# Two attention blocks in one kernel: first loads in another order, one bound from two products, the 64-row projections side by side, and joint statistics

### Which function is being tuned?

```
h = group_norm(x)                       # 32 groups, gamma, beta
q, k, v = conv1x1(h) with wq, wk, wv    # 256 -> 256
w = softmax(q^T k / 16)                 # 1024 x 1024
x1 = x + conv1x1(w v, wo)
att = fa fa^T                           # fa = x1 as 256 x 1024, channel attention
E = softmax(max(att) - att)
out_ch = beta * (E fa) + x1
fb, fc = conv1x1(x1) with wb, wc        # 256 -> 32
s = softmax(fb^T fc)                    # 1024 x 1024
out_pos = alpha * (fd s^T) + x1         # fd = conv1x1(x1) with wd, 256 -> 256
out = out_ch + out_pos
```

### What does the change do?

- **First loads.** gn_w and gn_b go first on ACT's queue, then wk and wq; wo and wv are issued by ACT only behind its step `wkA`. SP loads x of image 0 in four parts, then bq, and waits for the last part before it issues wd and the rest. Biases of wb and wc are loaded to all 128 partitions (four small loads for three).
- **G's bound from two products.** Before, wq's row sums were multiplied by the bound of the normalised input, bq was added, and TG was one product with abs(wk). Now TG is two products side by side, one with wq's row sums alone and one with abs(bq), and `gs` multiplies and adds behind it. The step that waited for the bound (`rb`) becomes `qb` and `bb`, which need it no more.
- **FB and FC of both halves side by side.** The weights stand as 64 columns (wb, wc). FBC.b is one step of 12 matmuls; those of the first 512 pixels write PSUM rows 0 to 63, those of the second rows 64 to 127, in turn. ACT makes four copies for each half, DVE two low halves.
- **Joint statistics.** Images 1 to 3 share one MEAN, VAR, `spread`, `gvar`, `rstd`, affine step; one MX, `bnd` and `sF` serve all four images. All of `bn.1`, `bn.2`, `bn.3` so stand in the start.
- **Orders.** All five lists are written anew.

```diff
+GROUPED = slice(0, 1), slice(1, BATCH)
 PE_ORDER = """
-    BG MEAN.0 WO HX VAR.0 A TG W B G.0.0 MEAN.1 SV S0.0.0 S0.0.1 S0.0.2 S0.0.3 G.0.1 V.0.0 VAR.1 S0.0.4 S0.0.5 V.0.1
+    HX MEAN.0 BG VAR.0 WO TG A B G.0.0 W S0.0.0 SV MEAN.1 S0.0.1 S0.0.2 S0.0.3 G.0.1 V.0.1 VAR.1 S0.0.4 S0.0.5 V.0.0
...
 ACT_ORDER = """
-    hWO wkA wqA x0h.0.0 x0h.0.1 x0h.1.0 hA hW1 x0h.1.1 cB hG.0.0 hB exp0.0.0 exp0.0.1 a0.0.0 a0.0.1 exp0.0.2 hG.0.1
+    wkA wqA x0h.0.0 hWO hA x0h.0.1 x0h.1.0 cB x0h.1.1 hG.0.0 hW1 exp0.0.0 a0.0.0 hB exp0.0.1 a0.0.1 exp0.0.2 hG.0.1
...
 DVE_ORDER = """
-    hb bn.0 gb spread.0 hs gvar.0 rb st1.0 x0n.0.0 x0n.0.1 gs hw x0l.0.0 lA x0l.0.1 bn.1 x0n.1.0 cb x0n.1.1 aB
-    spread.1 lG.0.0 lS max0.0.0 max0.0.1 r0.0.0 max0.0.2 r0.0.1 b0.0.0 lB b0.0.1 max0.0.3 lG.0.1 r0.0.2 r0.0.3
+    hb bn.0.0 bn.0.1 hs spread.0 qb bb gb gvar.0 hw st1.0 gs x0n.0.0 x0n.0.1 x0n.1.0 x0l.0.0 lA x0l.0.1 bn.1 x0n.1.1
+    bn.2 lG.0.0 aB cb bn.3 max0.0.0 lS spread.1 r0.0.0 max0.0.1 max0.0.2 r0.0.1 b0.0.0 max0.0.3 lB b0.0.1 lG.0.1
...
             for m in range(CH):
-                sp.dma_start(xs[0][:, m, :], x_dram[0, :, m, :]).then_inc(x0_loaded[m], 16)
+                for h in range(CHUNKS):
+                    sp.dma_start(xs[0][:, m, cols(h, QC)], x_dram[0, :, m, cols(h, QC)]).then_inc(x0_loaded[m][h], 16)
+            load_v(BQ, bq, bq_loaded)
+            sp.wait_ge(x0_loaded[1][1], 16)
             load_w(wd_sb, wd, block1_loaded)
...
                 if name == "wkA":
                     act.wait_ge(wk_loaded, 16)
                     act.activation(abs_w[:, 0:CH, :], wk_sb, ACT.Abs).then_inc(wk_abs, 1)
+                    load_w(wo_sb, wo, wo_loaded)
+                    load_w(wv_sb, wv, wv_loaded)
...
                     for m in range(CH):
-                        last = pe.matmul(ps[:, 0:C], h_wide[:, m, :], abs_w[:, m, :], start=(m == 0), stop=(m == CH - 1))
+                    for w, wide in enumerate((h_wide, bq_wide)):
+                        for m in range(CH):
+                            last = pe.matmul(ps[:, w * C:(w + 1) * C], wide[:, m, :], abs_w[:, m, :], start=(m == 0),
+                                             stop=(m == CH - 1))
...
                 for k in range(CH):
-                    last = product(ps[0:3 * C8, 0:QC], both(bbc_w, every, k, every), x1_of(b, c, k, every),
-                                   k == 0, k == CH - 1)
+                    for n, (w, x) in enumerate(((0, 0), (0, 1), (1, 0))):
+                        for c in range(CHUNKS):
+                            last = pe.matmul(ps[c * 2 * C8:(c + 1) * 2 * C8, 0:QC], bbc_w[w][:, k, :],
+                                             x1_of(b, c, k, every)[x], start=(k == 0 and n == 0),
+                                             stop=(k == CH - 1 and n == 2))
...
+                    for parts, row, places in ((fb_parts, 2 * c, (0, 1)), (fc_parts, 2 * c + 1, (0, 2))):
+                        row = slice(row * C8, (row + 1) * C8)
+                        for place in places:
+                            last = high(parts[place * C8:(place + 1) * C8, half], ps[row, 0:QC],
+                                        scales[row, b, S_B:S_B + 1])
+                    last.then_inc(fbc_high, 1)
...
-                    pe.matmul(ps[:, 0:P], ones[:, :], x_diag[:, :], start=True, stop=True).then_inc(score_full[s], 1)
+                    pe.matmul(ps[:, 0:BATCH * P], ones_r[:, :], x_diag[:, :, :].rearrange("p b c -> p (b c)"), start=True, stop=True).then_inc(score_full[s], 1)
```

More of the change, by code:

```diff
@@ L32 @@
[L32 to L36, removed]
@@ L47 @@
[L47 to L51, removed]
@@ L233, in dual_attention_kernel @@
         turned = several("turned", CHUNKS)
-        x0_loaded, x_loaded = several("x0_loaded", CH), several("x_loaded", BATCH)
+        x0_loaded = [several(f"x0_loaded_{m}", CHUNKS) for m in range(CH)]
+        x_loaded = several("x_loaded", BATCH)
         out_stored = sem("out_stored")
@@ L511, in _ @@
                 elif name == "hFBC":
-                    s, ps = full(step[1:])
-                    half, b = cols(n[1], QC), n[0]
-                    high(fb_parts[0:2 * C8, half], ps[0:2 * C8, 0:QC], of_batch(b, S_B, rows=2 * C8))
-                    c_bias = scales[2 * C8:3 * C8, b, S_B:S_B + 1]
-                    high(fc_parts[0:C8, half], ps[2 * C8:3 * C8, 0:QC], c_bias)
-                    high(fc_parts[2 * C8:3 * C8, half], ps[2 * C8:3 * C8, 0:QC], c_bias)\
-                        .then_inc(score_staged[s], 1)
+                    b, c = n
+                    s, ps = full(f"FBC.{b}")
+                    half = cols(c, QC)
+                    for parts, row, places in ((fb_parts, 2 * c, (0, 1)), (fc_parts, 2 * c + 1, (0, 2))):
[4 more added lines that the diff above has]
+                    last.then_inc(fbc_high, 1)
                 elif name == "cA":
@@ L884, in _ @@
                 elif name == "lFBC":
-                    s, ps = staged(step[1:])
-                    half, b = cols(n[1], QC), n[0]
-                    low(fb_parts[2 * C8:3 * C8, half], ps[0:C8, 0:QC], fb_parts[0:C8, half],
-                        of_batch(b, S_B, rows=C8))
-                    low(fc_parts[C8:2 * C8, half], ps[2 * C8:3 * C8, 0:QC], fc_parts[2 * C8:3 * C8, half],
-                        scales[2 * C8:3 * C8, b, S_B:S_B + 1]).then_inc(score_done[s], 1)
+                    b, c = n
+                    s, ps = wait_full(f"FBC.{b}")
+                    half = cols(c, QC)
+                    dve.wait_ge(fbc_high, CHUNKS * b + c + 1)
+                    for parts, row, high_place, place in ((fb_parts, 2 * c, 0, 2), (fc_parts, 2 * c + 1, 0, 1)):
+                        row = slice(row * C8, (row + 1) * C8)
+                        last = low(parts[place * C8:(place + 1) * C8, half], ps[row, 0:QC],
+                                   parts[high_place * C8:(high_place + 1) * C8, half], scales[row, b, S_B:S_B + 1])
+                    last.then_inc(fbc_low if c == 0 else score_done[s], 1)
                 elif name == "sA":
```

343 lines of the change are left out of this document (188 added, 155 removed).

### Where does the old version spend its time?

The page is one execution under the profiler, slowest core; times in us unless marked ns, Lnnn a source line. Parts: engine busy times, 40 slices in busy tenths (PEclk is TensorE's granted clock), DMA queues, the critical chain, the costliest instruction groups (busy, mean ns, idle before and its releaser), DMA issues.

```text
span 412.5 us, 5690 instructions
## 1 busy us (share of the span) xinstructions
PE 391.2 (95%) x2018; PEld 204.4 (50%) x2018; DVE 303.0 (73%) x556; ACT 257.6 (62%) x384; POOL 49.1 (12%) x50
## 2 busy tenths in 40 slices
...
GB/s 233 206 102 2 102 104 102 103 87 137 84 88 82 99 131 113 52 203 118 87 128 132 75 70 94 79 135 65 147 102 154 71 120 107 163 154 102 209 250 51
DMA packets 155019, 47.89 MB, mean 116 GB/s; under 512 B 151600, under 2 KB 152944, under 8 KB 154992
## 3 DMA queue, kind: packets, MB, share of 16 engines
...
## 4 chain that ended last, share of the span: by engine, by line
PE 89%; DVE 5%; DMA 3%; issue 1%; POOL 1%; SPq 0%; POOLq 0%; DVEq 0%
PE sum_ps L954 15%; PE sum_ps L955 15%; PE sum_ps L956 15%; PE score_ps L954 12%; PE score_ps L955 12%; PE score_ps L956 12%; PE score_ps L1081 3%; PE score_ps L1102 3%; DMA vecs<-in_L_conv_gn_b_dram 2%; DMA land<-pieces 2%; DVE bn_raw L800 1%; PE score_ps L1111 1%; DVE pieces L572 1%; DVE xn L609 0%; DVE x L940 0%
## 5 line engine op out<-in xcount | busy, mean ns | idle before, releaser
L572 DVE SCALAR_TENSOR_TENSOR pieces<-exps,recip,pieces 128x1024 f16<-128x1024 f32 x64 | 85.7, 1343 | 22.2 <-ACT pieces L442 22.0
L442 ACT ACTIVATE pieces<-exps,recip 128x1024 f16<-128x1024 f32 x64 | 72.5, 1141 | 33.1 <-DVE recip L778 18.3
L770 DVE TENSOR_REDUCE negmax<-score_ps 128x1 f32<-128x1024 f32 x64 | 77.9, 1217 | 13.7 <-PE score_ps L956 9.6
L430 ACT ACTIVATE exps<-score_ps,negmax_s,block 128x1024 f32<-128x1024 f32 x32 | 38.4, 1199 | 27.8 <-DVE negmax_s L771 21.7
L430 ACT ACTIVATE exps<-score_ps,negmax_s,scales 128x1024 f32<-128x1024 f32 x32 | 38.4, 1199 | 24.5 <-DVE negmax_s L771 14.2
L954 PE MATMUL score_ps<-xn_h,g_h 128*128 128x512 f16 x128 | 49.0, 383 | 2.4 <-DVE g_l L569 2.4
L954 PE MATMUL sum_ps<-land,v_h 128*128 128x512 f16 x128 | 48.5, 379 | 1.2 <-DMA land<-pieces 1.1
L956 PE MATMUL score_ps<-xn_h,g_l 128*128 128x512 f16 x128 | 49.3, 385 | 0.0
L955 PE MATMUL score_ps<-xn_l,g_h 128*128 128x512 f16 x128 | 49.2, 385 | 0.0
L954 PE MATMUL sum_ps<-land,fd_h 128*128 128x512 f16 x128 | 48.5, 379 | 0.0
L956 PE MATMUL sum_ps<-land,v_l 128*128 128x512 f16 x128 | 48.5, 379 | 0.0
...
## 6 DMA issues: line engine op xcount, KB each, us to landing
...
land<-pieces SPq DMA_TRANSPOSE x64, 4.3
...
```

The costliest lines, as they stand in the source:

```text
L430: act.activation(exps[:, n % 2, :], score_ps[s][:, :], ACT.Exp, bias=negmax_s[:, at], scale=unit_of(use), accum_out=rowsum[:, at]).then_in ...
L442: act.activation(pieces[:, n % 2, 0, :], exps[:, n % 2, :], ACT.Copy, scale=recip[:, n % RING:n % RING + 1]).then_inc(high_piece, 1)
L572: return dve.scalar_tensor_tensor(dst, src, scale, high_part, ALU.mult, ALU.subtract)
L770: link(dve.tensor_reduce(negmax[:, at], ps[:, :], AX.X, ALU.max, negate=True))
```

### What were the times without the change?

| what | value |
|---|---|
| three runs | 414.27, 415.64, 415.68 us; median 415.64 |
| profiled execution, its own time | 414.23 us |
| its span, first to last instruction | 412.5 us |
| PE busy | 391.2 us (95%) |
| DVE, ACT, POOL busy | 303.0 (73%), 257.6 (62%), 49.1 (12%) us |
| mean granted TensorE clock | 0.993 of full |

### What did the forecast say?

Up to 30.45 us a chain of transfers, DVE and small matmuls sets the pace, then PE to 408 us. FBC 4.5, statistics 1.2 and start 1.3 sum to 7.0 us off 414.2, giving 407.2, put at 407.8; range 403.5 to 412.3.

### What happened to the run time?

Run time went down by 1.3%.

The changed kernel takes 410.38 us (median of 4 runs, 408.6 to 411.56), the kernel before beside it on the same chip 415.66 (414.27 to 416.35). The ratio is 0.9873, with a 95% interval of 0.9826 to 0.9921. The forecast was 407.8, the range 403.5 to 412.3. So the change makes the kernel 5.3 us faster, where 7.0 were forecast from a profiled execution of 414.2 (7.8 from the median of 415.64). The profiled execution of the changed kernel took 408.60 us, with a span of 406.1; before they were 414.23 and 412.5.

A forecast was written before the change was run, and what follows sets the result against it.

The forecast's parts named there:

- FBC: 4.5 forecast: FBC's matmuls in overlapping pairs save 5.2 us, less 0.7 for changes of array split; bounds 5.2 and -1.4.
- The pause that gave their bound: Weight loads paused 0.17 us at the 32-row transposes; eight such changes in FBC cost at most 1.4 us.
- The rival of serial halves: FBC's halves run one after another, mode changes on top: total gain 1.8 us, time 413.0; chance 0.13.
- efficiency of 0.79: FBC estimate from the skill page's 2.38 times for three products: 1.6 times for two, saving 3.9 us.
- The slower rival: S2.b.0 waits for fb and fc, whose chain takes 6.9 us; at 3 us per image, 420; chance 0.05.
- Statistics: 1.2 forecast: Removing MEAN.2, MEAN.3, VAR.2, VAR.3 and three MX from PE's stream saves 1.2 us; bounds 0.9 and 1.5.
- The start: 1.3 forecast: Earlier loads and new lists bring S0.0.1 forward; 1.3 us taken, bounds -2 and +3.5.
- the slow branch: S0.0.0 runs at the slow clock and ends 2.2 us later; S0.0.1 at 34.3 us, 0.6 us gained.
- the start gives nothing: A load (image 3, wo) lands late or PE stays slow for longer: 409.5 to 411; chance 0.13.
- the fast branch: S0.0.0 runs at full clock; S0.0.1 starts at 33.0 us, 1.9 us gained.
- the 1.1 us wait for land stays: From S0.0.1 to the first sum the list is unchanged, so PE's 1.1 us wait for land remains.
- The start's rival of full gain: Early image 0 and gn_b, S0.0.0 warm, or S0.0.1 not held: +2.2 us more, 405.5; chance 0.2.

The follow-up runs named there:

- 2: Changed kernel with a wait on PE between the six matmuls of one FBC half and the six of the other: 416.36 us, ratio 1.0032.
- Experiment 5: Changed kernel with MX.0 placed two steps of the sum O0.0.0 later on PE: 407.55 us, ratio 0.982.
- e7: The changed kernel run again unchanged, six runs, for its spread: 410.27 us, ratio 0.9881; its profiled execution had clock 1.0.
- 6: Experiment 5 plus unread filler matmuls on PE, 8 ahead of S0.0.0 and 7 behind MEAN.1: 407.69 us, ratio 0.9828.
- 10: As 8, with hw and x0n.1.0 moved on DVE from ahead of x0l.0.0 and lA to behind x0l.0.1: 406.53 us, ratio 0.9816.
- 8: As 6, plus unread small float32 matmuls, 12 ahead of HX and 8 ahead of MEAN.0: 406.73 us, ratio 0.9804.
- 12: As 10, with G's bound made from one product as before the change: 406.97 us, ratio 0.982.

### Why was the prediction right, point by point?

**What bounds.** Right. What was taken off PE behind 34 us came back in the time, and DVE's 8.0 us less and ACT's 4.8 us more did not.

**FBC: 4.5 forecast, 4.3 measured.** The halves run at the same time, six pairs in six pitches, and 2 shows from the other side that this overlap is all of the gain: without it the kernel is no faster than before. The ends were taken at 0.7 us and measure 4 x 0.21 = 0.85. The pause that gave their bound was a fair measure, at 0.09 and 0.11 for a change instead of 0.17. The rival of serial halves had leaned on the Trainium skill, TensorE: Matmul & The Clock Gate, Part 3 (what overlaps), by which only another row group lets weight loads overlap. Here both halves use the same rows, and 12 matmuls pass in 1.51 us: read as a rule on column halves it does not hold. The efficiency of 0.79 that the prediction worked out from that page would have given a saving of 3.9 us (an estimate from it); the trace has 4.3.

**The slower rival.** False: no wait of PE for `fb_parts` or `fc_parts`, in spite of a computed slack of 0.4 us. The cover was counted in PE's pitches, and it sufficed.

**Statistics: 1.2 forecast, 1.2 less 1.15.** The products removed were priced, the operation that feeds the remaining one was not. "The DVE work saved has no price, since DVE does not bound" was true of what was saved and was silent on when the joined product's inputs are ready: three of the four diagonals took 0.28 us each, and the fourth met a product on POOL and took 2.15. Experiment 5 hides half of that wait, worth 0.6 us. The 1.2 itself is 1.78 less 0.60 by PE's starts.

**The start: 1.3 forecast, 0.2 in this profile.** The chain was right in its links, with an error at its first one. gn_b was put at 4.5 us and came at 6.53, 5.2 us after its issue: a landing near the slow end of the earlier trace rows (5.3), not in the middle. The last part of image 0 was put at 6.7 us and landed at 8.6, 6.4 us after its issue, the slowest of the four loads:

```profile
DMA to landing us min/median/max: 2.8/4.8/6.4
```

So even with gn_b in time the last `bn` could not have ended before 9.2 (8.6 and a quarter of 2.46). As it was, `bn` ended at 9.98 and not at 8.1, and G.0.0 came at 20.88 instead of 19.9. `gs` waited for TG as foreseen. S0.0.0 came at 27.40 (26.8), S0.0.1 at 34.50, against 33.0 with S0.0.0 at full clock and 34.3 at the slow one. The prediction set these against 34.9, where S0.0.1 before started at 34.68, so its two gains of 1.9 and 0.6 us were really 1.7 and 0.4. The forecast took a value between these two; the first profile shows the slow branch, that of e7 the fast one (33.42, 1.3 us gained). The measured median of 410.38 lies where the rival *the start gives nothing* had put the time (409.5 to 411), but for neither of its reasons: no load held the start, and PE was at half clock for some 3.4 us by the granted clock from 28 to 34 us, as before the change (0.67 from 30 to 34 and 0.97 from 34 to 45 us, 3.3). The forecast's 1.3 us is what the fast branch gives. So the two-branch form of the estimate was right, and which branch comes is not a property of the program but of the execution. Image 3 was no issue: DVE has no wait for it. Nor did "the 1.1 us wait for land stays" hold; it went in both profiles of the changed kernel, and a wait for `land` of 0.5 us is back in 6 (at 156 us). Why it went was not traced.

**What would have to go for the full gain.** The start's rival of full gain (405.5) needed S0.0.1 unheld. Experiments 4, 10 and 11 say why it is not to be had by reordering: MEAN.1 later (4), less ahead of G.0.0 (10) and `bn` later (11) each move the same wait to the next place. DVE works for 9.97 of the 10 us from 20 to 30 us in e7's profile, and is itself the bound there. Loads alone (3) bring 1.3 us by their ratio (1 - 0.9969 of 415.3), though nothing at S0.0.0; where that arises was not traced.

**Outside the span.** The sum took the 1.7 us around the span as fixed. They are 2.5 in the changed kernel and in those of its variants that were looked at for it, and 1.7 to 1.8 in the kernel before and in 3. (Four runs of 8, 10 and 12 have 3.1 to 3.9.) That took 0.8 us of the gain. It does not come from the loads, since 3 has them; from which of the other parts is open.

**The sum.** 4.3 (for 4.5), 0.2 (for 1.3), 1.2 - 1.15 (for 1.2), 1.1 for `land` (for 0), -0.8 outside the span (for 0) and 0.7 of short pauses (for 0) make 5.6 (for 7.0). FBC and the statistics' own 1.2 are right by their mechanism. The other misses are of both signs, most of them about 1 us, and that they leave only 1.4 us between forecast and measurement is luck.
